# First layer of a four-layer kernel: three tiles in flight on TensorE and VectorE, residual added by TensorE, gamma and beta looked up ahead, half 0's routing behind tile 7

## The edit

- TensorE runs ahead: up product of tile t+2, then down product of tile t, between the transposes of tiles t and t+1. `keep_busy` is gone.
- The down product's bank now gets the bias product (128 columns), and x itself by a product of `x_t` with the identity. The 512 KB load of x in token rows is gone.
- Gamma and beta of all tiles are looked up before the tiles, in banks 2 to 5, and copied by ScalarE to `gb`.
- VectorE: no addition of x, scale and shift as two fused operations, and the statistics of two tiles and of both norms in separate places, so that its program interleaves three tiles.
- Half 0's router, ranks, places and block experts come after tile 7 on TensorE. VectorE's share of them is interleaved with tiles 5 to 7.
- The zero rows for the scatter are written after tile 5's copy, 7,740 bytes in a row each, instead of first. The time embedding comes after the routing of half 0.
- SyncE issues the weights of the first 8 expert blocks before it reads half 0's rows back (g == 8), where it was after 2 blocks.

```diff
@@ SyncE
             sp.dma_start(early[:, :], early_d).then_inc(d_early, 16)
+            sp.dma_start(table_raw[:, :], tables_d).then_inc(d_table, 16)
             sp.dma_start(x_t[:, :], x_t_d).then_inc(d_xt, 16)
-            sp.dma_start(table_raw[:, :], tables_d).then_inc(d_table, 16)
...
-                if t == 0:
-                    sp.dma_start(rows_tm[:, :, :], x_tm_d).then_inc(d_xtm, 16)
...
             for g in range(NBLK):
-                if g == 2:
+                if g == MSLOTS:
                     gathered(0)
-                if g == MSLOTS:
                     sp.wait_ge(o_done, T)
@@ GpSimd
-            for t in range(T):
-                row_norm(t, 0)
-                row_norm(t, 1)
-                if t == 4:
-                    token_norm(0)
-                if t == T - 2:
-                    for i in range(4):
-                        spread(0, i)
+            row_norm(0)
+            turned_norm(0)
+            row_norm(1)
+            for t in range(1, 5):
+                row_norm(t + 1)
+                turned_norm(t)
+            row_norm(6)
+            token_norm(0)
+            turned_norm(5)
+            row_norm(7)
+            turned_norm(6)
+            for i in range(4):
+                spread(0, i)
+            turned_norm(7)
             for i in range(4, TOPK * 4):
                 spread(0, i)
@@ ScalarE
+            def fresh_rows():
+                act.wait_ge(xg_zeroed, 1)
+                act.dma_start(xg_d.rearrange("(p b) d -> p b d", p=P), xg[:, :, :]).then_inc(d_zero, 16)
...
+            gelu(0)
+            gelu(1)
+            for t in range(T - 2):
+                h_copy(t)
+                if t == 5:
+                    fresh_rows()
+                if t == 4:
                     softplus()
-                if t == 4:
-                    layer_scale(0)
-                    squares(0)
+                gelu(t + 2)
+            h_copy(6)
+            layer_scale(0)
+            h_copy(7)
+            squares(0)
+            rows_out(0)
             router_exp(0)
+            time_embedding()
@@ VectorE
             def residual(t):
-                o = bank[O_BANK[t % 2]]
+                o, own = bank[O_BANK[t % 2]], stat[:, t % 2, 0, :]
                 dve.wait_ge(o_done, t + 1)
-                link(dve.tensor_tensor(row[:, :], o[:, 0:D], rows_tm[:, t, :], ALU.add))
-                row_stats(row[:, :], 0)
+                link(dve.bn_stats(own[:, 0:6], o[:, 0:D]))
+                then(dve.bn_aggr(own[:, 6:8], own[:, 0:6]), var_ready, t + 1)
+
+            def residual_scale(t):
+                dve.wait_ge(gb_ready, t // 2 + 1)
+                dve.scalar_tensor_tensor(row[:, t % 2, :], bank[O_BANK[t % 2]][:, 0:D], stat[:, t % 2, 0, 6:7], gb[:, t, 0, :],
+                                         ALU.subtract, ALU.mult).then_inc(o_read, 1)
 
             def residual_norm(t):
-                o = bank[O_BANK[t % 2]]
-                link(normalised(row[:, :], row[:, :], 0, 2 * t + 1))
-                link(dve.tensor_tensor(row[:, :], row[:, :], o[:, 2 * D:3 * D], ALU.mult))
-                then(dve.tensor_tensor(row[:, :], row[:, :], o[:, 3 * D:4 * D], ALU.add), o_read, t + 1)
+                own = row[:, t % 2, :]
+                dve.wait_ge(o_read, t + 1)
+                dve.wait_ge(rstd_ready, t + 1)
+                link(dve.scalar_tensor_tensor(own, own, rstd[:, t % 2, 0:1], gb[:, t, 1, :], ALU.mult, ALU.add))
...
+            residual(5)
+            rotate_norm(3)
+            residual_scale(5)
+            residual_norm(4)
+            rotate(4)
+            center(0)
+            residual(6)
+            residual_scale(6)
+            residual_norm(5)
+            token_variance(0)
+            rotate(5)
+            residual(7)
+            residual_scale(7)
+            scale_rows()
+            rotate_norm(4)
+            affine_rows(0)
+            residual_norm(6)
+            choose_first(0)
+            choose_second(0)
+            rotate(6)
+            count_blocks(0)
+            rotate_norm(5)
+            places(0)
+            experts_in(0)
+            residual_norm(7)
+            rotate(7)
+            rotate_norm(6)
+            experts_out(0)
+            rotate_norm(7)
@@ TensorE
-            def keep_busy(out, n):
-
-                for i in range(n):
-                    mm(out[:, i % 4 * P:(i % 4 + 1) * P], ident, ident)
...
+            def gamma_beta(i):
+
+                for t in (2 * i, 2 * i + 1):
+                    at = t % 2 * 2 * D
+                    ins = mm(bank[2 + i][:, at:at + 2 * D], onehot[:, t * P:(t + 1) * P], table[:, F + 2 * D:F + 4 * D])
+                ins.then_inc(gb_done, 1)
...
@@ l0_down
-                keep_busy(o, FILL_TURN)
+                mm(o[:, 0:D], onehot[:, t * P:(t + 1) * P], table[:, F:F + D], True, False)
+                mm(o[:, 0:D], x_t[:, t * P:(t + 1) * P], ident, False, False)
+                pe.wait_ge(d_wo[t % TSLOTS], 16 * J * (t // TSLOTS + 1))
                 pe.wait_ge(h_fm_ready, t + 1)
-                mm(o[:, :], onehot[:, t * P:(t + 1) * P], table[:, F:TABLE], True, False)
...
+            l0_up(0)
+            l0_up(1)
...
             for t in range(T):
-                l0_up(t)
+                l0_turn(t)
+                if t == 0:
+                    rotation(4, 5, 6, 7)
                 if t == 6:
-                    hf_turn(0)
-                if t == 7:
-                    block_experts(0)
-                l0_turn(t)
+                    l2_turn(3)
+                if t + 2 < T:
+                    l0_up(t + 2)
                 l0_down(t)
-                if t >= 1:
-                    l2_turn(t - 1)
-                if t == 5:
-                    logits(0)
-                if t == 6:
-                    ranks(0)
-                    base(0)
-            l2_turn(T - 1)
+                if 3 <= t <= 5:
+                    l2_turn(t - 3)
+            l2_turn(4)
+            logits(0)
+            hf_turn(0)
+            ranks(0)
+            base(0)
+            l2_turn(5)
+            block_experts(0)
+            l2_turn(6)
+            l2_turn(7)
+            ada()
             gather_turn(0, 0)
```

More of the change, by code:

```diff
@@ L121, in build @@
         affine = sb("affine", [P, 4, B])
-        stat = sb("stat", [P, 2, 8])
-        rstd = sb("rstd", [P, 2])
+        stat = sb("stat", [P, 2, 2, 8])
+        rstd = sb("rstd", [P, 2, 2])
         stat4 = sb("stat4", [P, 4, 8])
@@ L131, in build @@
         turned = sb("turned", [P, D])
-        row = sb("row", [P, D])
+        row = sb("row", [P, 2, D])
         rot_c = sb("rot_c", [P, T, 8])
@@ L198, in build @@
         ffn_h = sb("ffn_h", [P, 2, C, P])
+        region_g = [free[0]]
         sc = sb("sc", [P, 4, J * P])
@@ L234, in build @@
         out_tm = sb("out_tm", [P, T, D], at=list(region_s))
+        gb = sb("gb", [P, T, 2, D], at=list(region_g))
         xg_d = nc.dram_tensor("xg_rows", (SLOT_BLOCKS * P, DX), F32).ap()
@@ L282, in build @@
         angles_ready, rot_row_ready = sem("angles_ready"), sem("rot_row_ready")
-        affine_ready = sem("affine_ready")
-        setup_done, wo_bias_ready = sem("setup_done"), sem("wo_bias_ready")
-        o_read, var_ready = sem("o_read"), sem("var_ready")
+        o_read, var_ready, var2_ready = sem("o_read"), sem("var_ready"), sem("var2_ready")
+        gb_done, gb_ready, rstd2_ready = sem("gb_done"), sem("gb_ready"), sem("rstd2_ready")
         nrm_ready = sem("nrm_ready")
@@ L429, in _, with power @@
             link(pool.memset(minus_half[:, :], -0.5))
-            def power(out, in_, eps, ready, shifted=veps):
+            def power(out, in_, eps, ready, shifted):
                 n = in_.shape[1]
@@ L440, in token_norm, with row_norm, turned_norm @@
                 power(sums[:, 2, :], sums[:, 1, :], 1e-8, srstd_ready, token_veps)
-            def row_norm(t, n):
-                pool.wait_ge(var_ready, 2 * t + n + 1)
-                power(rstd[:, n:n + 1], stat[:, n, 7:8], (1e-12, 1e-5)[n], rstd_ready)
+            def row_norm(t):
+                pool.wait_ge(var_ready, t + 1)
+                power(rstd[:, t % 2, 0:1], stat[:, t % 2, 0, 7:8], 1e-12, rstd_ready, veps[:, 2 * t:2 * t + 1])
+            def turned_norm(t):
+                pool.wait_ge(var2_ready, t + 1)
+                power(rstd[:, t % 2, 1:2], stat[:, t % 2, 1, 7:8], 1e-5, rstd2_ready, veps[:, 2 * t + 1:2 * t + 2])
             def spread(hv, i):
@@ L571, in _ @@
         def _(act):
[L572 to L577, removed]
+            act.wait_ge(d_table, 16)
+            act.activation(table[:, :], table_raw[:, :], ACT.Copy).then_inc(table_hi_ready, 1)
             b7 = bank[7]
@@ L581, in _, with time_embedding @@
             act.activation(hyp[0:64, 0, :], b7[0:64, 0:32], ACT.Copy).then_inc(hyp_ready, 1)
+            act.wait_ge(b1_turned, 1)
+            act.activation(b1_rows[:, :], bank[H_BANK[0]][0:E, :], ACT.Copy).then_inc(b1_rows_ready, 1)
             act.wait_ge(hyp_done, 2)
```

(168 more changed lines are left out.)

29 lines of the change are left out of this document (5 added, 24 removed).

## The program it belongs to

```python
# layer 0: one expert per sample
h = gelu(einsum('bsh,bhi->bsi', x, Wi[idx]) + bi[idx])        # 128 -> 512
o = einsum('bsi,bih->bsh', h, Wo[idx]) + bo[idx]              # 512 -> 128
r = o + x
y = (r - mean(r)) * rsqrt(var(r) + 1e-12) * gamma[idx] + beta[idx]
# layer 1: rotate pairs of features by theta and phi of the sample
# layer 2: layer norm, norm over the tokens of a sample, hypernetwork affine,
#          router, top 2 of 8 experts 128 -> 512 -> 128 with relu, residual
# layer 3: adaptive layer norm (from a time embedding), attention with bias and mask, FFN
```

## Baseline

| | |
|---|---|
| time, median of 3 | 263.65 us |
| the profiled execution: its own time / its span | 260.92 us / 259.1 us |
| TensorE busy | 194.4 us (75%) |
| VectorE / ScalarE / GpSimd busy | 112.4 / 113.5 / 116.8 us |
| HBM read / written | 40.76 / 4.54 MB |
| mean granted TensorE clock | 0.867 |
| clock granted from 76 to 83 us | 0.50 |

### Profiler output for the unedited kernel

The page is one execution under the profiler, slowest core; times in us unless marked ns, Lnnn a source line. Parts: engine busy times, 40 slices in busy tenths (PEclk is TensorE's granted clock), DMA queues, the critical chain, the costliest instruction groups (busy, mean ns, idle before and its releaser), DMA issues.

```text
span 259.1 us, 5219 instructions
## 1 busy us (share of the span) xinstructions
PE 194.4 (75%) x1746; PEld 164.6 (64%) x1746; DVE 112.4 (43%) x382; ACT 113.5 (44%) x319; POOL 116.8 (45%) x151
## 2 busy tenths in 40 slices
PE   1699799984999203999999895998746778345775
PEld 1568477654668102999989794997734767233664
DVE  1450655575561450263500329821299845036431
ACT  1356311320302120465556565299722754961533
POOL 4000222243117184079777898999645443311220
PEclk9999999996875755699999999799995799955699
DMA  6999999899002317999779948920120000000001
GB/s 182 210 376 403 404 374 324 295 323 343 8 0 67 136 43 218 390 378 355 266 229 251 377 168 260 342 77 30 41 84 3 0 14 10 10 10 3 1 13 30
DMA packets 29580, 45.64 MB, mean 176 GB/s; under 512 B 3306, under 2 KB 12266, under 8 KB 29298
## 3 DMA queue, kind: packets, MB, share of 16 engines
q1 hardware_dynamic: 26146, 41.30, 46.8%
q0 software_dynamic: 1472, 3.03, 3.2%
q10 hardware_dynamic: 1936, 0.99, 2.4%
HBM read 40.76 MB, written 4.54 MB: 175 GB/s over the span
## 4 chain that ended last, share of the span: by engine, by line
PE 48%; DVE 15%; ACT 13%; POOL 9%; issue 8%; DMA 6%; POOLq 0%; SPq 0%; DVEq 0%; ACTq 0%
PE bank L1242 44%; POOL y_rows L468 3%; ACT hid L651 3%; ACT kx L677 2%; DMA early<-in_early 2%; DVE sc L1118 2%; DMA y_rows<-eo,back_u 1%; PE bank L1311 1%; DVE smax L1122 1%; ACT vb L688 1%; ACT ffn_h L715 1%; POOL xg_rows L456 1%; DVE rows_tm L1090 1%; POOL sums L435 1%; DMA xg<-xg_rows 1%
## 5 line engine op out<-in xcount | busy, mean ns | idle before, releaser
L651 ACT ACTIVATE hid<-bank,b_col 128x128 f32<-128x128 f32 x120 | 34.2, 369 | 26.1 <-PE bank L1242 25.9
L468 POOL DMA_INDIRECT y_rows<-eo,back_u x30 | 29.7, 990 | 19.4 <-ACT eo L660 12.7
L1242 PE MATMUL bank<-l_w,hid 128*128 128x128 f32 x240 | 33.2, 282 | 6.3 <-DVE eo L1084 3.5
L1242 PE MATMUL bank<-xg_t,l_w 128*128 128x128 f32 x240 | 34.5, 292 | 1.4 <-ACT xg_t L640 1.4
L1242 PEld LDWEIGHTS bank<-l_w,hid 128*128 128x128 f32 x240 | 29.8, 195 | 7.7 <-ACT hid L651 3.8
L1242 PEld LDWEIGHTS bank<-xg_t,l_w 128*128 128x128 f32 x240 | 31.4, 205 | 2.3 <-ACT xg_t L640 2.0
L434 POOL TENSOR_SCALAR veps<-stat 128x1 f32<-128x1 f32 x16 | 3.5, 221 | 62.0 <-DVE stat L868 62.0
L1242 PE MATMUL bank<-early 128*128 128x128 f32 x154 | 26.8, 321 | 5.5 <-DMA early<-in_early 5.5
L1242 PEld LDWEIGHTS bank<-early 128*128 128x128 f32 x154 | 23.5, 229 | 11.6 <-issue 6.1
L604 ACT ACTIVATE gel<-bank 128x512 f32<-128x512 f32 x8 | 4.8, 595 | 37.9 <-PE bank L1242 37.9
L456 POOL DMA_INDIRECT xg_rows<-hfx,place_u x16 | 16.1, 1008 | 4.7 <-issue 4.7
(11 more groups left out here) (214 smaller groups left out, 407.8 us busy)
## 6 DMA issues: line engine op xcount, KB each, us to landing
l_w<-in_w SPq DMA_DIRECT2D x60, 256.0 KB, 3.9
l_w<-in_wi SPq DMA_DIRECT2D x32, 256.0 KB, 5.2
l_w<-in_wo SPq DMA_DIRECT2D x32, 256.0 KB, 5.9
bias<-in_fside SPq DMA_DIRECT2D x1, 2048.0 KB, 10.8
xg<-xg_rows SPq DMA_DIRECT2D x2, 709.5 KB, 6.7
late<-in_late SPq DMA_DIRECT2D x1, 1026.0 KB, 9.1
yk<-y_rows SPq DMA_DIRECT2D x8, 128.0 KB, 2.3
xg_rows<-xg ACTq DMA_DIRECT2D x1, 967.5 KB, 14.8
```

What stands on the lines that cost most here:

```text
L468: pool.indirect_dma_start(y_d[hv][:, :], bass.IndirectOffsetOnAxis(ap=back_u[:, hv, k:k + 1], axis=0), eo[:, g % EO, :], None).then_inc(d_ ...
L651: act.activation(hid[:, g % HID, w], bank[HID_BANK[g % 2]][:, w], ACT.Relu, bias=b1_col[:, hv, c, k:k + 1]).then_inc(relu_ready, 1)
L1242: return pe.matmul(out, lhsT, rhs, start=start, stop=stop)
```

## Measured

Slower: a run takes 1.3% more time than it did.

The changed kernel takes 266.88 us (median of 4 runs, 265.53 to 267.63), beside 263.6 us (4 runs, 261.8 to 263.95) for the kernel before: 1.0133 times as long, 95% interval 1.0069 to 1.0196. The forecast was 250.0 us. The profiled execution took 266.44 us, with a span of 264.6 us.

The account below looks back on a forecast made before the run. Layer 0 was taken to be bound by DMA, at 5.2 us a tile; half 0's read-back would go out near 84.5 instead of 97.82 us, so 263.65 - 13.3 gives about 250.0 us, range 243.0 to 256.5.

Parts of the forecast that it names:

- the 13 us that didn't come: Half 0's read-back going out near 84.5 us instead of 97.82, 13.3 us sooner, nearly all of it reaching the end.
- the tile of 5.2 us: Layer 0: 2.1 MB of weights a tile at 406 GB/s take 5.2 us, more than TensorE's remaining 3.7 us.
- the last weights landing near 48.5 us: End of layer 0's loads: from about 7 us on, eight tiles take 41.5 us.
- tile 7 ending near 53: End of layer 0's tiles, near 53 us, after the last weights land near 48.5; half 0's chain then follows.
- the 84.5 forecast: Half 0's read-back goes out near 84.5 us, behind eight pairs of weight issues, instead of 97.82.
- the forecast had 15.5 (53 to 68.5): Half 0's routing after tile 7, centre through ranks and places, starting near 53 and ending near 68.5 us.
- The read-back behind the weights: On SyncE eight pairs of weight issues, 1.6 us each, precede the read-back: near 84.5, with scatters in DRAM near 82.
- a shift of the read-back: Experts behind the read-back keep their pace, set by TensorE and GpSimd's scatters, so nearly all of 13.3 us reaches the end.
- The rival: Without fillers the granted clock halves, tiles cost over 6.5 us, read-back no sooner: near 266 us; held unlikely, slower 0.04.

## Review

### Why the prediction was wrong

**The main cause of the 3.3 us lost.** Two parts of the change meet. Half 0's expert numbers and its places are now found back to back after tile 7, so eight blocks' weights (4 MB, issued from 90.2 to 102.2 us) and the eight scatters (87.7 to 99.0 us) are in flight together, and the read-back follows at once. The last scatter took 4.97 us to land and the read-back 4.92 us, instead of 2.32 and 2.94. In the profiled executions that is 4.6 us, beside 2.5 us by which the last scatter was issued later and 1.7 us gained behind it: together the 5.5 us between the two spans. With the read-back alone put back to where it stands after two blocks' weights, the transfers took 2.3 and 3.0 us, and in a second trace 2.4 and 3.1. On one chip the median fell from 267.11 to 261.76 us, beside 262.02 for the kernel before; this gain rests on five of the changed kernel's six runs, since the sixth took 261.87. The same late read-back in the kernel before left both transfers short (2.46 and 2.91 us), since there the scatters end over three microseconds after the last weights are issued. What it costs in time there stays open: 0.4 us between the medians, but 0.2 to 2.4% by the ratio.

The Trainium skill, page "DMA: Bandwidth & Descriptors", section "Queues, rings and completion order", says that each DMA engine takes turns between the queues that it has work for, a packet at a time. The traces agree with that as far as they go, since GpSimd's scatters slowed to 4.97 us under SyncE's loads; they don't show the packets.

**The cause of the 13 us that didn't come.** The forecast step that failed is the tile of 5.2 us, worked out from 2.1 MB at 406 GB/s, with the last weights landing near 48.5 us and tile 7 ending near 53. Tile 7's Wi landed at 61.9 and its down product ended at 71.7, 18.7 us after the forecast; the read-back went out at 103.0, 18.5 us after the 84.5 forecast. So the error was all there by the end of the tiles. Two things set that:

- SyncE. For each tile it reads four expert numbers into registers (2.3 us) and issues eight loads (3.8 us). Its first four tiles went out at 5.10, 11.31, 17.95 and 24.15 us, 6.2 to 6.6 us apart. One tile's 2.1 MB in 6.2 us are an estimated 338 GB/s, and SyncE asks for no more. The 406 GB/s that I divided by came from a window in the kernel before where loads that had queued up behind others (x's 512 KB, and zero rows that took 28% of the DMA engines' time from 10 to 20 us) were still being drained. In that kernel too the tiles went out 6.2 to 7.3 us apart, so its TensorE, at 6.15 us a tile with fillers, was no slower than SyncE. Its loads of tile 7 went out at 53.18; from 5.10 on at 6.2 us a tile they would have gone out at 48.5, so a freer TensorE could have won at most some 4.7 us there. With experts fixed, so that nothing is read, the DMA rate rose from 331 to 387 GB/s, tile 7's up product started 9.3 us sooner (up to 2.8 us of it because the first loads needn't wait for the expert numbers), and the kernel took 248.1 us, beside 257.42 us for the same kernel with the reads (on another chip).
- The slots. The change puts the up product of tile t+2 ahead of the down product of tile t. So a slot comes free only when the weights two tiles on have landed, and the four slots work as about two. Tile 7's loads went out at 54.92; with the down product first they went out at 51.27, and that edit alone gave 259.81 us, though on another chip than the changed kernel's 266.88.

**Half 0's routing.** It needs tiles 0 to 3 only, and in the kernel before its centering starts at 51.86 us. In the changed kernel it starts at 69.08, since the programs of VectorE, TensorE and ScalarE now put the last steps of tile 3 behind tile 5's down product and tile 7's up product. From there to the places (86.8) it took 17.7 us; the forecast had 15.5 (53 to 68.5). So the chain itself was sized about 2 us too short, and what was far off was when it could start. On top of the down product first and the early read-back, taking these steps out from behind tile 7 gave 253.93 us, beside 257.42 without (on another chip). How much of that is this edit stays open: its last scatter went out at 91.12, and in the one trace with the down product first alone at 91.38.

**The read-back behind the weights.** I charged 2.5 us for it, as issue time on SyncE. None of that was paid: the read-back went out at 103.01, just as the last scatter landed. The true price was that of transfers that slow each other, 4.6 us between the last scatter's issue and the transposes. I had also put nearly all of a shift of the read-back through to the end, and that held: in all eleven traces it takes 156.2 to 158.5 us from the experts' first transposes to the end. In the changed kernel 7.2 us of delay there became 5.5 us. The weights loaded ahead don't explain the 1.7 us: it is 158.3 us in the kernel before and 158.5 with its read-back late, 156.6 in the changed kernel and 156.6 with its read-back early. The cause stays open.

**The rival.** I gave a fall of the granted clock a time of 266 us, and the time came out at 266.88; that is a coincidence, and the clock is not shown to be the cause. It did fall, to 0.75 between 40 and 50 us. With the fillers put back it was 1.00 from 40 to 70 us and the kernel still took 268.1 us; with the down product first it was 0.51 from 50 to 60 us, and the kernel took 259.81. What the lower clock costs by itself no run shows.

**What holds.** The fillers and the wide lookup did leave TensorE's way. With the read-back early, the down product first and half 0's steps taken out from behind tile 7 the restructured kernel took 253.93 us, inside the range that I gave the change, and beat the old one, 0.9618 of it (0.9489 to 0.9747). What stays open is the exact worth of the down product's place and of that freed routing in microseconds: they were timed beside the changed kernel on other chips only, and the kernel before differs by several microseconds from run to run there.

### What to carry to other kernels

Before dividing bytes by the best rate seen, look at when the loads are issued. The distance between two tiles' first issues on the queue's engine is a floor that no free TensorE lowers, and a best rate can be a backlog being drained. A product placed ahead of the one that frees a buffer takes buffers away from the prefetch. When two stages are moved together, ask which transfers will now overlap: the prefetch of eight weight blocks left the scatter and the read-back as short as they were in one schedule, and made them 4.6 us longer in the other. And work that needs only the first tiles must not stand, in any engine's program, behind something that waits for the last one.

### What the runs showed of the hardware

- An indirect scatter of 128 rows of 516 bytes landed 2.3 to 2.5 us after its issue with no weights issued in the 3 us before it, and 5.0 to 5.7 us after it with 256 KB weight loads in flight; the read-back of 258 KB took 2.8 to 3.1 us behind the first and 3.6 to 5.2 us behind the second.
- The DMA share on the page is no gauge of what is left: from 30 to 40 us, with layer 0's loads alone, the engines moved 331 GB/s at 0.95, and 387 GB/s at 1.05 once SyncE issued them faster.
- Reading one expert number into a register cost SyncE about 0.57 us (2.3 us for four), more than issuing a load of 256 KB (3.8 us for eight, 0.47 each).
